# The second layer's experts: the row turn between the up and the down products

### What is the reference?

```python
C = int(math.ceil(CAPACITY_FACTOR * T / E))          # 320 rows for each of 32 experts
buf = buf[:E * C].reshape(E, C, H)
g = jnp.einsum('ech,ehf->ecf', buf, w_gate)
u = jnp.einsum('ech,ehf->ecf', buf, w_up)
y = jnp.einsum('ecf,efh->ech', jax.nn.silu(g) * u, w_down)
```

### Which lines change?

Two lists of stages are put in another order. On TensorE the turn of item t-1 comes ahead of the down products of item t-3; on ScalarE the high parts of item t-1's rows (`high_part`) come ahead of the copies of item t-3's output (`keep`). No operation, wait, buffer or lag is changed.

```diff
@@ -1523,7 +1523,7 @@
 
                 for stage in (x_high, silu, kept):
                     stage.open(act)
-                pipelined(act, 4, E1, 4, (2, gates), (3, keep), (1, high_part))
+                pipelined(act, 4, E1, 4, (2, gates), (1, high_part), (3, keep))
 
             @block.tensor
             def _(pe):
@@ -1569,7 +1569,7 @@
 
                 for stage in (turned, up, down):
                     stage.open(pe)
-                pipelined(pe, 4, E1, 4, (2, up_products), (3, down_products), (1, turn))
+                pipelined(pe, 4, E1, 4, (2, up_products), (1, turn), (3, down_products))
```

### Where does the old version spend its time?

The page is one execution under the profiler, slowest core; times in us unless marked ns, Lnnn a source line. Parts: engine busy times, 40 slices in busy tenths (PEclk is TensorE's granted clock), DMA queues, the critical chain, the costliest instruction groups (busy, mean ns, idle before and its releaser), DMA issues. The chain is left out here.

```text
span 4475.2 us, 69573 instructions
## 1 busy us (share of the span) xinstructions
PE 3674.4 (82%) x20878; PEld 3011.3 (67%) x20880; DVE 2477.6 (55%) x4973; ACT 1678.5 (38%) x2977; POOL 1983.0 (44%) x1754
## 2 busy tenths in 40 slices
PE   7038895999999999999654399999978859999998
PEld 7025664888888888888543277777767746777776
DVE  4037994333333333333377577777753347777776
ACT  1016662322233322233110355555533335555553
POOL 1028882333334333332486154444536634445444
PEclk9989997999999999999755699999989979999999
DMA  4122332111111111110286122222125521111111
GB/s 148 80 68 79 94 97 79 56 37 47 57 42 50 47 38 56 45 44 27 81 252 202 50 64 66 66 66 66 57 73 158 168 92 49 55 54 53 56 51 34
DMA packets 220449, 336.06 MB, mean 75 GB/s; under 512 B 24816, under 2 KB 162800, under 8 KB 220096
## 3 DMA queue, kind: packets, MB, share of 16 engines
q1 hardware_dynamic: 200208, 279.74, 19.5%
q0 software_dynamic: 18432, 50.36, 3.7%
q10 hardware_dynamic: 1584, 3.15, 0.2%
HBM read 187.98 MB, written 145.16 MB: 74 GB/s over the span
## 5 line engine op out<-in xcount | busy, mean ns | idle before, releaser
L1081 POOL TENSOR_TENSOR m_ht_lo<-m_act,m_ht_hi 128x492 fp32r<-128x492 f32 x320 | 399.0, 1247 | 938.7 <-DVE m_ht_hi L1033 938.7
L1117 ACT ACTIVATE m_gate<-m_pG,m_gate_bias 128x492 f32<-128x492 f32 x320 | 215.3, 673 | 985.6 <-PE m_pG L1160 955.4
L1039 DVE SCALAR_TENSOR_TENSOR m_prod<-m_pH,m_cols,m_gate 128x492 f32<-128x492 f32 x320 | 233.6, 730 | 581.9 <-ACT m_gate L1117 455.5
L1175 PE MATMUL m_pO<-m_w_hi,m_ht_hi 128*123 128x256 f32 x1280 | 370.6, 290 | 48.7 <-POOL m_ht_lo L1081 47.3
L1175 PE MATMUL m_pO<-m_w_hi,m_ht_lo 128*123 128x256 f32 x1280 | 359.7, 281 | 0.0
L1175 PE MATMUL m_pO<-m_w_lo,m_ht_hi 128*123 128x256 f32 x1280 | 359.4, 281 | 0.0
L1858 POOL TENSOR_TENSOR mb_seg_hi<-mb_da_hi,mb_upto 128x1024 fp32r<-128x1024 f32 x64 | 120.8, 1888 | 410.7 <-DVE mb_yz L1964 367.0
L1858 POOL TENSOR_TENSOR mf_seg_hi<-mf_da_hi,mf_upto 128x1024 fp32r<-128x1024 f32 x64 | 120.8, 1888 | 400.3 <-DVE mf_yz L1964 358.7
L1175 PEld LDWEIGHTS m_pO<-m_w_hi,m_ht_hi 128*123 128x123 f32 x1280 | 235.8, 184 | 65.6 <-POOL m_ht_lo L1081 63.7
L1160 PE MATMUL m_pH<-m_xt_hi,m_w_hi 128*128 128x492 f32 x640 | 246.9, 386 | 23.2 <-issue 23.2
L1160 PE MATMUL m_pG<-m_xt_lo,m_w_hi 128*128 128x492 f32 x640 | 251.6, 393 | 0.0
(11 more groups left out here) (447 smaller groups left out, 10876.3 us busy)
## 6 DMA issues: line engine op xcount, KB each, us to landing
m_raw<-in_w_experts SPq DMA_DIRECT2D x32, 768.0 KB, 4.8
dram_buf<-zeros SPq DMA_DIRECT2D x32, 615.0 KB
m_x_in<-dram_buf SPq DMA_DIRECT2D x40, 492.0 KB
dram_out<-m_out SPq DMA_DIRECT2D x40, 492.0 KB
dram_xt<-c_xt SPq DMA_DIRECT2D x64, 256.0 KB, 3.0
mf_xt<-dram_xt SPq DMA_DIRECT2D x64, 256.0 KB
mb_xt<-dram_xt SPq DMA_DIRECT2D x64, 256.0 KB
dram_buf<-zeros SPq DMA_DIRECT2D x32, 320.0 KB
```

The source lines that it names most:

```text
L1039: v.scalar_tensor_tensor(out=prod[hc % 2][:], in0=pH[hc % 2][:], scalar=cols[:, 0, bass.ds(e, 1), hc:hc + 1].rearrange("p o c -> p (o c)") ...
L1081: p.tensor_tensor(ht[1][:, hc, :], act_f[hc % 2][:], ht[0][:, hc, :].bitcast(F32), ALU.subtract).then_inc(h_low.sem, 1)
L1117: a.activation(gate[hc % 2][:], pG[hc % 2][:], ACT.Identity, bias=gate_bias[u][:, hc:hc + 1]).then_inc(gated.sem, 1)
L1175: last = t_.matmul(pO[half][0:GP, t, :], ht[a][:, hc, sub * GP:(sub + 1) * GP], pj(b, u, hc), start=(n == 0), stop=(n == 3 * HC - 1))
```

### What were the times without the change?

| | before |
|---|---|
| median of 3 runs | 4478.58 us |
| the profiled execution's own time | 4476.98 us |
| its span in the trace | 4475.2 us |
| TensorE (PE) busy | 3674.4 us, 82% |
| VectorE (DVE) busy | 2477.6 us, 55% |
| GpSimd (POOL) busy | 1983.0 us, 44% |
| ScalarE (ACT) busy | 1678.5 us, 38% |

### What did the forecast say?

It took a TensorE loop of about 8.66 us per expert as the bound; the closed chain's 12.4 us, taken as 3.4 us more over 30 steps, added about 102 us: 4581 us, range 4535 to 4640.

### Faster or slower?

Change in run time: +3.7%.

The changed kernel takes 4642.69 us, the median of 4 runs (4639.0 to 4648.02), against 4477.06 us before. The ratio is 1.0369, with a 95% interval of 1.0351 to 1.0387: 165.6 us more. The profiled execution took 4642.75 us, its span is 4641.0 us.

What follows compares the result with a forecast made beforehand.

Steps and rivals of the forecast that it cites:

- this chain: SyncE's store, rows' issue and landing, then turn and down products close in one step: a loop of 12.4 us against 8.66.
- TensorE's idle time of 1.14 us behind each turn: On TensorE, the wait for VectorE's x_lo goes, as x_hi copies and x_lo subtractions run under the down products.
- The chain's transfer terms: In SyncE's queue: 0.74 us from down products to store, 3.02 to the rows' issue, 5.11 to their landing.
- The discount: In the chain's loop, some landings probably quicker than the late one read: 3.4 us more per step taken, not 3.7.
- the price of the turn and the down products: On TensorE, turn and down products enter the 12.4 us loop as 1.2 + 2.3 us.
- the clock might fall: TensorE busy about 60% of the stage; a lower clock would lengthen turn and down products, covered by the range's upper end.
- the 3.4 us that it took: Growth of the stage's loop over 30 steps holding both a turn and down products: about 102 us more.
- The way to the other side: Rows land before up products end; loop about 7.2 us, time 4436 us; chance 0.05 of faster by over 0.2%.

### Why the direction was right and the size was not

**The main cause.** The change lets a transfer's round trip into every step of the loop, the time from one expert's turn (the six transposes of its rows) to the next expert's. SyncE issues in program order: the store of an output, then the next weights, then the next rows. The store waits for the down products. Once the down products stand behind the turn that needs those rows, the chain rows, turn, down products, output copy, store, next rows runs through once for each expert. The loop grew from 8.66 to 13.88 us, 162 of the 165.6 us. The proof is the run that moved only the store one step later in SyncE's order: the same changed kernel then took 4427.39 us, 50 us less than before the change, with a loop of 6.89 us and TensorE busy for all of a window of 40 us. The prediction named this chain and its direction, slower; that was right.

**What the change was worth by itself.** The prediction said that TensorE's idle time of 1.14 us behind each turn, its wait for the low parts of the rows, would go. It did. With the store moved out of the way in both kernels, the reordering saves 29.7 us (4457.12 to 4427.39).

**The chain's transfer terms** were forecast as 0.74 us from the down products to the store's issue, 3.02 to the rows' issue and 5.11 to their landing, 8.87 us together. The loop shown after the change has 0.66 + 2.76 + 5.49 = 8.91 us, and the average over the 29 closed loops (from the third turn on, the first with down products behind it) is 0.64 + 2.64 + 5.35 = 8.63. These held, and were 7 us too much over the whole stage. The discount from a loop of 12.4 us to one of 12.06, for landings thought quicker than the one read, was a small error the other way, worth 9 us: the average landing took 5.35 us, not less than 5.11.

**The step that failed** is the price of the turn and the down products, put into the sum as 1.2 + 2.3 us, their durations at full clock. These two lie on the chain, right behind the wait for the rows. TensorE idled 4.5 to 5.7 us there in 28 of the closed loops, its granted clock fell within that wait to the lower of its two levels (1.2 in place of 2.4 GHz), and the turn and the down products ran at it:

```profile
3519.40:3523.00 3.60, 3.58 (x24) 3.32 (x23) 0.49 (x1) 0.81 (x2) 1.24 (x1) 0.99 0.30 91
3523.00:3528.00 5.00, 0.00 (x0) 0.00 (x0) 0.96 (x3) 0.44 (x1) 1.69 (x2) 0.83 0.79 223
3528.20:3533.00 4.80, 4.73 (x19) 3.84 (x20) 1.85 (x3) 0.88 (x2) 0.89 (x1) 0.50 0.00 0
```

These are windows of the changed kernel (start:end, length, then PE, PEld, DVE, ACT and POOL busy; clock, DMA share, GB/s). In the first, the up products, the clock is 0.99; in the second TensorE is idle and the clock falls on the way, 0.83 on average; in the third, turn and down products, it is 0.50. The two took 1.83 + 4.21 us in the loop that starts at 3513.32, and 1.80 + 3.87 us on average over the 29 closed loops, where 1.2 + 2.3 had been put in. The up products, most of which got the full clock back, are hidden in the wait and gain nothing from it.

Filling the wait with 32 useless products for each expert brought the clock from 0.74 to 0.97 over 360 us of the stage and the time from 4642.69 to 4599.19 us. These 43 us are less than the clock's whole price, since the added products cost 7.6 us of their own ahead of the first closed loop, and in 6 loops the down products still ran at the lower clock. At full clock the two take 1.14 + 2.39 us, so the clock costs the changed kernel about 29 x 2.14 = 62 us, an estimate from these rows.

The prediction saw that the clock might fall, from the page's slices in which a TensorE busy 3 to 6 tenths had a clock of 5 to 7 tenths (the third slice, busy 3 tenths, has 8, which it passed over), but left it to the upper end of its range, which at 4640 us was then 3 us too low. It should have stood in the sum. Over 29 closed loops, not the 30 of the forecast, the 3.4 us that it took make 99 us; the turn and the down products at their measured length add 29 x 2.17 = 63, the discount 9, and the transfers take 7 off. That is 164 us, where the 29 loops grew by 29 x 5.64 = 164 and the whole time by 165.6.

The Trainium skill, on the page "TensorE: Matmul & The Clock Gate", section "HAM oscillation — how this bites in real kernels", tells of a loop in which a wait for a transfer brings the clock down anew in every round; this trace agrees, with a mean clock of 0.50 to 0.60 over the turn and the down products behind each of the 28 long waits.

**The way to the other side** that the prediction named, rows that land before the up products end, would have given 4436 us. It did not come in the changed kernel, but it is what the later store brought about, at 4427.39 us.

**Which list did it.** Either alone is enough. With only TensorE's list changed the kernel took 4615.45 us; with only ScalarE's, 4540.08 us, since the copy of the output then waits in ScalarE's order for the high parts of rows that TensorE turns later. The prediction spoke of ScalarE's reordering only as a help to the low parts of the rows. That both together are 27 us slower than TensorE's alone goes with the clock (0.74 against 0.82 over the same 360 us): with TensorE's list alone its idle time comes in two pieces (1.71 and 3.34 us in the loop looked at), and the turn and the down products average 4.79 us in place of 5.67, which is 26 us over 29 loops. No run changed the clock alone between these two.

**The queue.** With the rows issued ahead of the weights the changed kernel took 4551.98 us, and the rows landed 3.40 us after their issue in place of 5.49 in the loops shown. The Trainium skill's page "DMA: Bandwidth & Descriptors", section "Queues, rings and completion order", says that each DMA engine consumes the descriptors of a ring in order; the 2.1 us saved by taking 768 KB out from in front agree with it.

### What carries over to other kernels?

Before moving a stage earlier on one engine, write down what its input waits for, through every engine's program order, and count how many steps lie between the wait and the work that it then delays. A loop that an engine closes through a queue (store, then load, on one issuing engine) can cost the whole round trip in each step once that count falls to one, as it did here; moving the store a step later took one line here. Where a forecast puts a new wait on TensorE, price the work behind the wait also at the lower clock.

### What did the runs show of the hardware?

The clock does not need the long waits of 4.5 to 5.7 us to fall. With the rows ahead of the weights TensorE waited 1.5 to 2.7 us for them ahead of each of the last 29 turns, and its granted clock over 300 us of the stage was 0.81; with only ScalarE's list changed the waits in three loops were 0.25, 1.18 and 2.45 us, beside the idle time of about 1.1 us behind each turn, and the clock was 0.82 over 290 us. The kernel before, with waits of at most 1.5 us for rows beside those 1.1 us, had 0.98 over 240 us. Adding 1024 products, about 4 us of TensorE's time for each expert, made the program 43 us faster. A TensorE busy in all 40 us of a window, with 208 GB/s of transfers beside it, kept a clock of 1.00.
